# A pre-norm layer of gated linear attention and routed experts: constants, weight loads, gate order and output bias rearranged

### Which function is being tuned?

```python
def attn(x, rms_w, Wf_w, Wf_b, Wzg_w, Wz_w, Wga_w, Wgb_w, Wout_w, Wout_b):
    xn = rmsnorm(x, rms_w)
    out_gate = silu(xn @ Wga_w.T) * (xn @ Wgb_w.T)
    f = sigmoid(xn @ Wf_w.T + Wf_b)
    z = (xn @ Wz_w.T) * sigmoid(xn @ Wzg_w.T)
    h = linear_scan(f, z)                 # h_t = f_t * h_(t-1) + z_t, over the tokens
    return (out_gate * h) @ Wout_w.T + Wout_b + x

def ffn(h, Wr, U, V, attr, Wa):           # 32 experts of rank 16, the best 2 of each token
    sc = h @ Wr.T
    g = softmax(sc) * top2_mask(sc);  g = g / (g.sum(-1) + 1e-8)
    out = sum_s g_s * (h @ U_s) @ V_s
    aw = sigmoid(attr @ Wa[0])
    return out * (0.9 + 0.2 * (g @ aw))

x = x + attn(layernorm(x), ...)
x = x + ffn(layernorm(x), ...)
```

### Which lines change?

Four things. The constants come in two loads in place of four, and nothing of the first chunk waits for them: ScalarE warms its Exp table on a zeroed tile, and the small matmul and Sigmoid over the expert attributes move behind the plain steps. GpSimd asks for weight set 0 when chunk 1 has landed, for sets 1 and 2 behind chunks 1 and 3, for sets 3 and 4 behind chunks 11 and 13, and for set 5 behind the last chunk. The plain steps run GA and GB of both token blocks before ZG, and ScalarE gates two column blocks at once, behind the eviction of the second. The output bias is loaded right after the first part of the output projection's tokens, into a free weight buffer and a tile of its own, and two small tiles of the expert part move to where it was.

```diff
-STEPS = [... ((GA, 0), (GB, 0), (ZG, 0), (GA, 1), (GB, 1), (ZG, 1), (Z, 0), (Z, 1), (F, 0), (F, 1)) ...]
+STEPS = [... ((GA, 0), (GB, 0), (GA, 1), (GB, 1), (ZG, 0), (ZG, 1), (Z, 0), (Z, 1), (F, 0), (F, 1)) ...]
...
-    bout = sg[:].bitcast(F32)
+    bout = [wset[:, 3584 + n * 1024:4608 + n * 1024].bitcast(F32) for n in range(3)] + [bout3[:]]
-    h2 = [wset[:, 4096:6144], wset[:, 11264:13312]]
-    gu = [wset[:, 6144:6656], wset[:, 6656:7168]]
+    h2 = [sg[:, 0:2048], wset[:, 11264:13312]]
+    gu = [sg[:, 2048:2560], sg[:, 2560:3072]]
...
# GpSimd
-        e.wait_ge(x_ld[2].sem, x_ld[2].at(2))
-        for m in range(3):
-            load_w(m)
+        e.wait_ge(x_ld[1].sem, x_ld[1].at(1))
+        load_w(0)
         for c in range(NC):
             xn_of(c)
-        for m in range(3, NSET):
+            if c in (1, 3):
+                load_w(c // 2 + 1)
+            if c in (11, 13):
+                load_w(c // 2 - 2)
+        for m in range(5, NSET):
             load_w(m)
...
# SyncE
         load_g(e, 0)
-        e.wait_ge(dve_gate.sem, dve_gate.at(NJ - 1, Z, 1, "12"))
-        e.dma_start(out=bout, in_=woutb_h[:, :].to_broadcast([128, D])).then_inc(...)
+        e.dma_start(out=wset[:, 3584:6656].bitcast(F32), in_=woutb_h[:, 0:1536].to_broadcast([128, 1536])).then_inc(...)
+        e.dma_start(out=bout[3], in_=woutb_h[:, 1536:2048].to_broadcast([128, 512])).then_inc(...)
         e.wait_ge(pe_prod.sem, pe_prod.at(LAST[NSET - 2], "P3"))
...
# TensorE
-            elif h == 0:
-                e.wait_ge(act_aw.sem, act_aw.at("all"))
...
-        e.wait_ge(const_ld.sem, const_ld.at("all"))
-        e.matmul(ps[0][:, 0:NE], wat[:, :], attrt[:, :], start=True, stop=True).then_inc(...)
...
         for h in range(NS):
-            if h in (0, 6):
+            if h in (0, 4):
                 for c in range(4):
-                    wait_evac(e, 4 * (h // 6) + c)
+                    wait_evac(e, h + c)
             step(h)
+            if h == 17:
+                e.wait_ge(att_ld.sem, att_ld.at("all"))
+                wait_evac(e, NC - 1)
+                e.matmul(ps[7][:, 0:NE], attwa[:, NE:NE + 128], attwa[:, 0:NE], start=True, stop=True).then_inc(...)
...
                 elif name == "P5":
+                    if g == 0:
+                        e.wait_ge(act_aw.sem, act_aw.at("all"))
...
# ScalarE
-        for dst, src in ((rmsw[:], rmsw_h), (wfb[:], wfb_h), (attrt[:], attrt_h), (wat[:], wat_h)):
-            e.dma_start(out=dst, in_=src[:, :]).then_inc(const_ld.sem, const_ld.mark("all"))
-        e.wait_ge(pe_aw.sem, pe_aw.at("all"))
-        e.activation(awb[:], ps[0][:, 0:NE], AF.Sigmoid).then_inc(act_aw.sem, act_aw.mark("all"))
-        e.wait_ge(const_ld.sem, const_ld.at("all"))
-        e.activation(junk[:, 0:1], rmsw[:, 0:1], AF.Exp)
+        e.dma_start(out=rmsfb[:], in_=rmsfb_h[:, :]).then_inc(rms_ld.sem, rms_ld.mark("all"))
+        e.dma_start(out=attwa[:], in_=attwa_h[:, :]).then_inc(att_ld.sem, att_ld.mark("all"))
+        e.wait_ge(dve_init.sem, dve_init.at("junk"))
+        e.activation(junk[:, 1:2], junk[:, 0:1], AF.Exp)
         for c in range(5):
             scale_of(c)
+            if c == 1:
+                e.wait_ge(rms_ld.sem, rms_ld.at("all"))
             if c >= 1:
                 evac_of(c - 1)
         for h in range(NS):
             if 5 + h < NC:
                 scale_of(5 + h)
-            p, b, sc = STEPS[h]
-            if p in (GA, ZG, F):
-                e.wait_ge(pe_prod.sem, pe_prod.at("step", p, b, sc))
-                gate_of(0, p, 0, quarter(STEPS[h]), ps[step_bank(h)])
             if 4 + h < NC:
                 evac_of(4 + h)
+            p, b, sc = STEPS[h]
+            if sc == 1 and p in (GA, ZG, F):
+                for k in (h - 1, h):
+                    e.wait_ge(pe_prod.sem, pe_prod.at("step", *STEPS[k]))
+                    gate_of(0, p, 0, quarter(STEPS[k]), ps[step_bank(k)])
+        e.wait_ge(pe_aw.sem, pe_aw.at("all"))
+        e.activation(awb[:], ps[7][:, 0:NE], AF.Sigmoid).then_inc(act_aw.sem, act_aw.mark("all"))
...
# VectorE
+        e.memset(junk[:], 0.0).then_inc(dve_init.sem, dve_init.mark("junk"))
         for c in range(5):
             stats_of(c)
             if c == 2:
-                e.wait_ge(const_ld.sem, const_ld.at("all"))
+                e.wait_ge(rms_ld.sem, rms_ld.at("all"))
```

More of the change, by code:

```diff
@@ L35 @@
 BANK_OF = {"11": BANK_A, "22": BANK_D, "21": BANK_B, "12": BANK_C}
-STEPS = [(p, b, sc) for p, b in ((GA, 0), (GB, 0), (ZG, 0), (GA, 1), (GB, 1), (ZG, 1), (Z, 0), (Z, 1), (F, 0), (F, 1))
+STEPS = [(p, b, sc) for p, b in ((GA, 0), (GB, 0), (GA, 1), (GB, 1), (ZG, 0), (ZG, 1), (Z, 0), (Z, 1), (F, 0), (F, 1))
          for sc in range(2)]
@@ L118, in emit_program @@
     wr_h = nc.dram_tensor("wr", [128, KD * NE], F32, kind="ExternalInput")
-    rmsw_h = nc.dram_tensor("rmsw", [128, KD], F32, kind="ExternalInput")
-    wfb_h = nc.dram_tensor("wfb", [128, KD], F32, kind="ExternalInput")
+    rmsfb_h = nc.dram_tensor("rmsfb", [128, 2 * KD], F32, kind="ExternalInput")
     woutb_h = nc.dram_tensor("woutb", [1, D], F32, kind="ExternalInput")
-    attrt_h = nc.dram_tensor("attrt", [AD, NE], F32, kind="ExternalInput")
-    wat_h = nc.dram_tensor("wat", [AD, 128], F32, kind="ExternalInput")
+    attwa_h = nc.dram_tensor("attwa", [AD, NE + 128], F32, kind="ExternalInput")
     id_h = nc.dram_tensor("idm", [128, 128], F32, kind="ExternalInput")
@@ L143, in emit_program @@
     idbf = E(nc.sbuf_tensor("idbf", [128, 128], BF16))
-    rmsw = E(nc.sbuf_tensor("rmsw_s", [128, KD], F32))
-    wfb = E(nc.sbuf_tensor("wfb_s", [128, KD], F32))
+    rmsfb = E(nc.sbuf_tensor("rmsfb_s", [128, 2 * KD], F32))
     wr_sb = E(nc.sbuf_tensor("wr_sb", [128, KD * NE], BF16))
-    attrt = E(nc.sbuf_tensor("attrt_s", [AD, NE], F32))
-    wat = E(nc.sbuf_tensor("wat_s", [AD, 128], F32))
+    attwa = E(nc.sbuf_tensor("attwa_s", [AD, NE + 128], F32))
+    bout3 = E(nc.sbuf_tensor("bout3", [128, 512], F32))
     awb = E(nc.sbuf_tensor("awb", [128, NE], F32))
@@ L161, in emit_program @@
     ps = [E(nc.psum_tensor(f"ps{i}", [128, 512], F32)) for i in range(8)]
+    rmsw, wfb = rmsfb[:, 0:KD], rmsfb[:, KD:2 * KD]
     def a_op(i, op):
@@ L213, in signal @@
         return signals[name]
-    const_ld = signal("const_ld", 16)
+    rms_ld = signal("rms_ld", 16)
+    att_ld = signal("att_ld", 16)
     idbf_ld = signal("idbf_ld", 16)
@@ L247, in emit_program @@
     act_route = signal("act_route")
+    dve_init = signal("dve_init")
     dve_ln = signal("dve_ln")
@@ L322, in sync_program @@
         load_g(e, 0)
-        e.wait_ge(dve_gate.sem, dve_gate.at(NJ - 1, Z, 1, "12"))
-        e.dma_start(out=bout, in_=woutb_h[:, :].to_broadcast([128, D])).then_inc(b_ld.sem, b_ld.mark("all"))
+        e.dma_start(out=wset[:, 3584:6656].bitcast(F32), in_=woutb_h[:, 0:1536].to_broadcast([128, 1536])
+                    ).then_inc(b_ld.sem, b_ld.mark("012"))
+        e.dma_start(out=bout[3], in_=woutb_h[:, 1536:2048].to_broadcast([128, 512])
+                    ).then_inc(b_ld.sem, b_ld.mark("all"))
         e.wait_ge(pe_prod.sem, pe_prod.at(LAST[NSET - 2], "P3"))
@@ L426, in bank_free @@
                 free(*GROUPS[g - 2], q)
-        e.wait_ge(const_ld.sem, const_ld.at("all"))
-        e.matmul(ps[0][:, 0:NE], wat[:, :], attrt[:, :], start=True, stop=True
-                 ).then_inc(pe_aw.sem, pe_aw.mark("all"))
         e.wait_ge(idbf_ld.sem, idbf_ld.at("all"))
@@ L434, in tensor_program @@
         for h in range(NS):
-            if h in (0, 6):
+            if h in (0, 4):
                 for c in range(4):
-                    wait_evac(e, 4 * (h // 6) + c)
+                    wait_evac(e, h + c)
             step(h)
+            if h == 17:
+                e.wait_ge(att_ld.sem, att_ld.at("all"))
+                wait_evac(e, NC - 1)
+                e.matmul(ps[7][:, 0:NE], attwa[:, NE:NE + 128], attwa[:, 0:NE], start=True, stop=True
+                         ).then_inc(pe_aw.sem, pe_aw.mark("all"))
             if 4 + h < NC:
@@ L605, in bias_of @@
                 e.wait_ge(dve_x1.sem, dve_x1.at(c - 1, n))
-            e.activation(ps[n][:], bout[:, n * 512:(n + 1) * 512], AF.Identity,
+            e.activation(ps[n][:], bout[n], AF.Identity,
                          bias=lnp[:, c * 12 + 9:c * 12 + 10]).then_inc(act_bias.sem, act_bias.mark(c, n))
@@ L1052, in host_layouts @@
     wr = np.ascontiguousarray(f32("L0_ffn_Wr").T.reshape(KD, 128, NE).transpose(1, 0, 2)).reshape(128, KD * NE)
-    rmsw = np.ascontiguousarray(f32("L0_attn_rms_w").reshape(KD, 128).T)
-    wfb = np.ascontiguousarray(f32("L0_attn_Wf_b").reshape(KD, 128).T)
+    rmsfb = np.concatenate([f32("L0_attn_rms_w").reshape(KD, 128).T, f32("L0_attn_Wf_b").reshape(KD, 128).T], axis=1)
+    rmsfb = np.ascontiguousarray(rmsfb)
     woutb = np.ascontiguousarray(f32("L0_attn_Wout_b").reshape(1, D))
-    attrt = np.ascontiguousarray(f32("L0_ffn_attr").T)
```

(7 more changed lines are left out.)

### Where does the old version spend its time?

How to read it: one execution, slowest core, us unless ns; L and a number is a source line. 1 busy time by engine, 2 the same in 40 slices (tenths; PEclk the granted TensorE clock), 3 DMA queues, 4 the chain that set the end, 5 groups by cost and what they waited for, 6 DMA issues and landing times.

```text
span 1429.3 us, 19910 instructions; the slowest of 8 cores (1421.4 to 1429.3 us)
## 1 busy us (share of the span) xinstructions
PE 1356.2 (95%) x6757; PEld 636.8 (45%) x6890; DVE 812.6 (57%) x1400; ACT 365.8 (26%) x733; POOL 61.1 (4%) x73
## 2 busy tenths in 40 slices
PE   1777999999999999999999999999989999999998
PEld 1443444444444444444444444444434444444444
DVE  4653775456547546554755654655455555555555
ACT  3792221212112121211212222121113232332321
POOL 2331000000000000000000000000000000000000
PEclk9998999999999999999999999999999999999999
DMA  9816549119364281461752232143096143332422
GB/s 249 257 56 98 97 89 133 30 30 138 69 84 80 45 118 28 87 93 30 105 89 43 56 64 36 26 88 58 27 305 247 60 144 101 129 122 82 144 89 89
DMA packets 32017, 139.89 MB, mean 98 GB/s; under 512 B 2832, under 2 KB 17328, under 8 KB 18864
## 3 DMA queue, kind: packets, MB, share of 16 engines
q0 software_dynamic: 7248, 59.94, 26.6%
q1 hardware_dynamic: 23856, 72.36, 15.3%
q10 hardware_dynamic: 816, 6.33, 1.4%
HBM read 174.43 MB, written 36.70 MB: 148 GB/s over the span
## 4 chain that ended last, share of the span: by engine, by line
PE 91%; ACT 3%; DMA 3%; issue 2%; DVE 1%; POOL 0%; ACTq 0%; DVEq 0%; POOLq 0%; SPq 0%
PE ps L407 62%; PE ps L575 16%; PE ps L492 4%; PE ps L522 4%; PE ps L397 3%; ACT aop L598 2%; DMA sg<-woutb 1%; PE ps L506 1%; DMA wat_s<-wat 1%; DMA wset<-wp 1%; PE ps L382 1%; DVE stats L750 1%; PE ps L518 0%; ACT L624 0%; ACT L586 0%
## 5 line engine op out<-in xcount | busy, mean ns | idle before, releaser
L407 PE MATMUL ps<-aop,wset 128*128 128x512 bf16 x4116 | 902.2, 379 | 4.4
L407 PEld LDWEIGHTS ps<-aop,wset 128*128 128x128 bf16 x4200 | 411.0, 98 | 495.5
L575 PE MATMUL ps<-aop,wset 128*128 128x512 bf16 x872 | 203.5, 382 | 7.9 <-ACT ps L606 6.6
L659 ACT ACTIVATE cu<-ps 128x512 f32<-128x512 f32 x75 | 44.8, 597 | 354.6 <-PE ps L407 343.1
L575 PEld LDWEIGHTS ps<-aop,wset 128*128 128x128 bf16 x896 | 86.8, 98 | 107.3 <-issue 9.8
L624 ACT ACTIVATE sg<-ps 128x512 bf16<-128x512 f32 x128 | 74.9, 598 | 162.2 <-DVE ps L876 67.0
L870 DVE TENSOR_TENSOR cu<-ps,cu 128x512 f32<-128x512 f32 x75 | 51.8, 691 | 95.2 <-PE ps L407 89.2
L885 DVE TENSOR_TENSOR ps<-ps,cu 128x512 f32<-128x512 f32 x75 | 52.2, 696 | 77.8 <-PE ps L407 77.8
L876 DVE TENSOR_TENSOR ps<-ps,cu 128x512 f32<-128x512 f32 x75 | 52.5, 700 | 72.2 <-PE ps L407 71.6
L397 PE MATMUL ps<-aop,wset 128*128 128x512 bf16 x311 | 78.1, 412 | 14.4 <-DMA wset<-wp 9.2
L873 DVE TENSOR_TENSOR cu<-ps,cu 128x512 f32<-128x512 f32 x75 | 51.9, 692 | 69.2 <-PE ps L407 68.4
(11 more groups left out here) (104 smaller groups left out, 825.6 us busy)
## 6 DMA issues: line engine op xcount, KB each, us to landing
wset<-wp POOLq DMA_DIRECT2D x45, 1024.0 KB, 10.0
aop<-x SPq DMA_DIRECT2D x16, 1024.0 KB, 17.7
wob<-wo POOLq DMA_DIRECT2D x4, 2048.0 KB, 27.3
wset<-x SPq DMA_DIRECT2D x8, 1024.0 KB, 6.5
fh<-x SPq DMA_DIRECT2D x8, 1024.0 KB, 5.2
gs<-og SPq DMA_DIRECT2D x28, 256.0 KB, 7.2
wset<-gs SPq DMA_DIRECT2D x8, 896.0 KB, 8.2
aop<-wob ACTq DMA_DIRECT2D x3, 2048.0 KB, 16.5
```

What stands on the lines that cost most here:

```text
L407: ins = e.matmul(out, w_op(m, wop)[:, kk * 128:(kk + 1) * 128], a_op(i, op)[:, kk * H:(kk + 1) * H], start=(kk == 0 and name in ("P1", "P6 ...
L575: ins = e.matmul(ps[n][:], tokens, wo_sb[n][:, k * 512:(k + 1) * 512], start=False, stop=(k == KD - 1), skip_group_check=True)
```

### What were the times without the change?

| what | value |
|---|---|
| time, median of 3 runs | 1431.62 us (1431.46 to 1433.05) |
| profiled execution | 1430.86 us, span 1429.3 us on its slowest core |
| spans of the 8 cores | 1421.4 to 1429.3 us |
| TensorE busy | 1356.2 us, 95% |
| VectorE busy | 812.6 us, 57% |
| ScalarE busy | 365.8 us, 26% |
| GpSimd busy | 61.1 us, 4% |
| chain that ended last | PE 91%, ACT 3%, DMA 3%, issue 2%, DVE 1% |

### What did the forecast say?

TensorE was taken to set the time nearly everywhere, the change acting where it waits. Gains 6.5 + 8 + 9.2 + 6.6 + 4 = 34.3 us, less 1.5 us: 1431.6 - 32.8 = 1398.8 us; predicted 1399 us, range 1390 to 1408 us.

### Faster or slower?

The kernel now needs 1.3% less time.

The changed kernel takes 1412.55 us (median of 4, 1411.74 to 1413.11), against 1431.54 us before in the same runs: a ratio of 0.9866, 95% interval 0.9849 to 0.9883. That is 19.0 us faster, where 32.8 us were forecast; 1412.55 us lies above the range of 1390 to 1408 us.

What follows compares the result with a forecast made beforehand.

Steps and rivals of the forecast that it cites:

- The first chunk starts 6.5 us sooner: Start: first normalisation on GpSimd near 14 us instead of 20.37 us, 6.5 us gained and carried to the first step.
- The plain steps gain 8 us: First twelve plain steps: gating in pairs saves ScalarE table loads; of TensorE's 10.9 us eviction waits, 8 us go.
- 8 loads and 10.2 us: Plain steps: gating in pairs means eight fewer table loads, 8 x 1.28 = 10.2 us of ScalarE.
- the rival that it would hold the PSUM banks and cost 39 us: Plain steps: gating pairs after the second eviction holds banks, 6.5 us at six pairs; about 1437 us; chance of slower 0.03.
- TensorE no longer waits for weight set 3: Behind the sixteen chunks: set 3, asked for after chunk 11, is there in time; 9.2 us gained.
- 2 us of low clock behind the wait: After the wait for weight set 3: matmuls no longer run at the low clock, 2 us gained.
- a wait of 6.6 us ahead of the output projection: Hand-over to the output projection: TensorE's wait for ScalarE's bias activations, ended by the bias load, goes; 6.6 us.
- the 2 us: Output projection's start: 22 matmuls at 0.315 instead of 0.219 us cost 2.1 us more; counted as 2 us gained.
- 1.5 us taken back: Output projection: last quarter of the output weight, still asked for at the products' end, is needed sooner; 1.5 us lost.

### Why was the prediction partly wrong?

The kernel became 19.0 us faster (1431.54 to 1412.55 us); 32.8 us had been forecast. The main cause of the gap is in the first 110 us: two side effects of the change, which the forecast put at nothing, used up most of what it saved there. One is the new order of the plain steps, which makes step 4 read the chunk that has just been transposed; with the order alone put back (gates still in pairs) the kernel took 1404.34 us, 8.2 us less. The other is that weight sets 1 and 2, asked for behind chunks 1 and 3, hold up the chunks in the DMA engines; with them asked for behind chunks 3 and 7 it took 1406.38 us, 6.2 us less. With the order put back and the two sets asked for behind chunks 3 and 5 it took 1400.60 us, 12.0 of the 13.6 us that the forecast of 1399 us was off.

Step by step, by the starts of the stages on the slowest core before (core 4) and after (core 0):

1. *The first chunk starts 6.5 us sooner, since nothing of it waits for the constants, and this is carried to the first plain step.* Right at the first transposition (22.56 to 15.40 us, 7.2 us), but it wasn't carried on to the first step: that gained 4.6 us (41.80 to 37.19 us). What failed is the assumption that the chunks would be there. The statistics of chunk 4 waited 5.23 us for its load and began at 30.30 us, hardly sooner than before (30.84 us, without a wait), and on each of the eight cores the first step began 6.5 to 6.9 us after those statistics did. With the two weight sets later it began at 34.7 us (median) in place of 37.6 us.

2. *The plain steps gain 8 us, since ScalarE, gating two at a time, loads fewer tables.* This is the main step that failed: from the first step to the last transposition the time went from 69.3 to 71.3 us, 2.0 us more in place of 8 us less. The saving itself was real, though its size in ScalarE's time was a little off: 7 table loads of 1.28 us = 9.0 us by the traces, not 8 loads and 10.2 us. With the gates step by step again the kernel took 1415.65 us (one run; the median span of a die's four cores, 1407.5 to 1409.2 us in the changed kernel, is 1411.0 to 1412.9 us there), so pairing is worth some 3 us in the new order; the rival that it would hold the PSUM banks and cost 39 us is ruled out. What was overlooked is that the same change moved the first read of the second token block from step 6 to step 4 (steps are counted from 0), right behind the transposition and eviction of the chunk that it reads. TensorE waited 3.89 us there, ScalarE then 5.23 us for the transposition behind that step, and the step took 5.79 us in place of 3.62 us, at a granted clock of 0.50 from 65 to 70 us. And chunk 6, there at 47.5 us (42.6 us before), left ScalarE idle for 2.9 us ahead of its chain of evictions. With the order put back and the two sets later, this stretch took 64.1 us on core 0 (33.97 to 98.06 us): 5 us less than before, so even then 3 us of the 8 are missing.

3. *TensorE no longer waits for weight set 3, asked for after chunk 11: 9.2 us, and 2 us of low clock behind the wait.* Right, though 1.4 us too much: the gap between the last transposition and the next step went from 10.2 to 2.1 us, and the eight steps behind it to the first group from 30.1 to 28.4 us: 9.8 us of 11.2. (That wait is from 112 to 121 us, so TensorE was below 90% beyond 107 us too.)

4. *The output bias, loaded sooner, ends a wait of 6.6 us ahead of the output projection, and 2 us of low clock.* The wait went: from the first group to the output projection 913.3 us became 906.5 us, 6.8 us less. The matmuls behind it run at 0.216 us from the start. But the 2 us isn't in the total: from there to the end the slowest core took 364.6 us before and 364.9 us after, as core 0 waits 1.88 us for the bias of the second chunk. None of the other seven cores has that wait, and still their gain is small (median of all eight 364.4 to 364.2 us); where they lose it again stays open.

5. *1.5 us taken back, since the last quarter of the output weight is needed sooner.* Core 0 has no wait for it; four of the other cores wait 0.4 to 1.1 us. With the old order of the steps, where the projection starts earlier, core 0 waits 1.2 us.

By these starts the slowest core gained 4.6 - 2.0 + 8.1 + 1.7 + 6.8 - 0.3 = 18.9 us, the difference of the spans (1429.3 to 1410.4 us).

How the weight sets hold up the chunks, the DMA engines' shares tell. From 15 to 48 us they are full, and GpSimd's queue with the weight sets takes 56.2% of their time, SyncE's with the chunks 44.4%; with the two sets asked for behind chunks 3 and 7 it is 37.8% and 62.9%, and 6.96 MB of the chunks come in, in place of 4.53 MB. So a load on GpSimd's queue does hold up one on SyncE's. The Trainium skill says in "DMA: Bandwidth & Descriptors", section "Issuing engines are not separate DMA queues", that transfers started by different engines run on the same 16 DMA engines and interleave; the trace agrees, by those shares.

### What carries over to other kernels?

When the order of steps changes while inputs still stream in, list for each step the last chunk that it reads and where that chunk then is in the pipeline; here a step that read what was transposed just before it turned two engines that overlap into two that take turns. A time saved on an engine counts only if its inputs are there sooner too: look whether the DMA engines are full in that stretch, and ask for a load that is needed later behind those that are needed first. A gain at the very start has to be followed to the end of the stretch before it goes into a sum.

### What was not expected of the hardware?

A weight set and a chunk both land 1 MB, but the set costs the DMA engines about twice as much: 37.8% of 33 us for 2.10 MB is 5.9 us of all sixteen per MB, against 62.9% for 6.96 MB, 3.0 us per MB. The set is read as 2 MB of float32 and written as 1 MB of bfloat16, and by the bytes read the two cost about the same; but the sets also come by another queue, GpSimd's, and no run parts the two. In the changed kernel a slice has mostly 170 to 260 GB/s while sets come in, against 310 to 350 elsewhere between 15 and 48 us, although the engines are as full. Asked for one after another instead of all three at 17.2 us, the sets landed 15 to 19 us after they were asked for (14.8 to 32.7 us before); chunk 6 in turn, asked for 7 us sooner (15.3 against 22.3 us on core 0), took 32.0 us to land, against 19.2 us before.
